# Selective-scan kernel: GpSimd's read-out of step 17 moved to step 7, and given to VectorE in the four batches with expert rows

## Chip, cores and metric

One core of one Trainium2 chip runs the whole program. The metric is the device time of one execution in microseconds (us), smaller is better. All data is fp32.

## What is computed

Eight sequences of 512 rows with 256 features go through four sublayers, each followed by a layer norm of `x + sublayer(x)`: a selective state-space layer (Mamba), a layer of 8 experts of which each row takes one, a second Mamba layer, and a feed-forward network made of butterfly matrices. The change touches only the two Mamba layers. Their core, cut from the reference:

```
u     = silu(conv(x) + conv_b)                 # 512 channels, 4 taps along the sequence
delta = softplus(dt_low @ dt_proj_w.T + b)     # dt_low, B, C: columns of u @ x_proj_w.T
dA    = exp(delta[..., None] * A)              # 16 states per channel
dBu   = delta[..., None] * B[:, :, None, :] * u[..., None]
h     = dA * h + dBu                           # along the 512 positions
y     = einsum('bdn,bn->bd', h, C)             # read-out: times C, summed over 16 states
out   = (y + u * D) * silu(z) @ out_proj_w.T
```

## The kernel before

**Batches and steps.** The two Mamba layers are 16 batches in a row: batches 0 to 7 are the eight sequences in the first layer, 8 to 15 the same in the second, with the expert layer between 7 and 8. A batch is 32 steps. A step holds 32 channels times 4 state groups on the 128 partitions, and two states of 512 positions each, so every elementwise instruction is 128x1024. Steps 0 to 7 belong to channel block 0, 8 to 15 to block 1, and so on (four blocks of 8 steps); each four steps form a group whose products are summed together.

**One step on the engines.**
- ScalarE (`decays`, L841 and L843) writes the decays exp(delta*A) into one of two halves of `ring` in PSUM, for step s into half s % 2. It may write those of step s+2 only once step s has been read out by VectorE, or, where GpSimd reads step s out, once its scan is done (the scan then writes into `dbu`, not into `ring`).
- GpSimd (`input_terms`, L595) writes the input terms into one of six buffers `dbu`. It works up to five steps ahead.
- VectorE (`scan`, L1477) runs the recurrence of the step.
- The read-out multiplies the result by C and writes `prod` (eight buffers). VectorE does it right behind its scan (`read_out`, L1487). In the steps that `by_pool` names, GpSimd does it (`read_out`, L607), in its own order: the read-out of step t stands behind the input terms of step t+5.
- TensorE (`state_sum`, L1208, with L1204 for `u * D` at every second group) sums the products of the four steps of group n. It waits for all four, those of VectorE and those of GpSimd, with `prod_made` and `pool_prod`.

**The order of the rest is written out by hand.** Beside the steps of one batch, the projections and the convolution of the next one are made, at step numbers held in the tables `PE_AT`, `ACT_AT`, `DVE_AT` and `POOL_AT`. Every engine runs its own list in order, and at a step number its own step work comes first. What bears on the change:
- On TensorE, group n is summed at step 4n+5. At step 8 stands the convolution of channel block 0 (L1132), at step 9 the sum of group 1 (steps 4 to 7) and then the convolution of block 1, at step 10 in batches 2 to 7 the gate logits of an earlier sequence (L1259), at step 11 the projections of x for blocks 2 and 3 (L1121), at step 13 the sum of group 2 and the convolution of block 2, at step 14 that of block 3.
- On ScalarE, behind the decays of steps 10, 11, 15 and 16, the convolution results of blocks 0, 1, 2 and 3 are taken out of PSUM (`take_conv`, L782); each waits for TensorE. Behind the decays of step 16 stand also the silu of z (L819, with a table load) and that of u (L787), so that the exponential's table is loaded anew for step 17.
- On GpSimd, two instructions (L562, L565) for one channel block of delta and delta*u stand ahead of the input terms of steps 1, 8, 15 and 28. In batches 8 to 10 four indirect gathers (L675) stand ahead of those of step 14.
- In batches 8 to 11, four of the second layer, the rows of the experts are added (`add_weighed`) and normalised between the steps 5 and 8 on VectorE and ScalarE. The last batch of a layer (7 and 15) prepares no next one; batch 15 starts the feed-forward network of the first sequence instead.

The rule for who reads out, before (L93, L292 to L293, with `Q = 4`):

```
POOL_READ = (1,)
def by_pool(t):
    return t % Q in POOL_READ
```

So GpSimd reads out steps 1, 5, 9, 13, 17, 21, 25 and 29 of each batch. The wait that sums stand behind (`state_sum`):

```
last = STEPS * g + Q * n + Q - 1
pe.wait_ge(prod_made, dve_reads(last))
pe.wait_ge(pool_prod, pool_reads(last))
```

Of the kernel before, what the change touches and what calls it, by code (L numbers as in the profile page):

```python
# [16 lines left out]
def build(nc, hbm, out):  # L17
    P = 128
    B, L, D = hbm["L0_x"].shape
# [19 lines left out]
    Q, DL = 4, 32  # L39
# [3 lines left out]
    with ctx:  # L43
# [46 lines left out]
        STEPS = GROUPS * Q  # L90
        DBU = 6
        PRODS = 2 * Q
        POOL_READ = (1,)  # L93
        SUM_LAG = 2
        with ExitStack() as own:
            def sb1(name, shape, dt=FP32):
# [176 lines left out]
        EARLY = 4  # L273
# [16 lines left out]
            return xT[:, f - 4, :] if f < 6 else g_cols[:, f - 6, :]  # L290

        def by_pool(t):  # L292
            return t % Q in POOL_READ  # L293

        def conv_count(g, c):

# [1173 lines left out]
        def _(dve):  # L1470
            def scan(g, s):

                dve.wait_ge(dA_ready, STEPS * g + s + 1)
                dve.wait_ge(dbu_made, STEPS * g + s + 1)
                t = STEPS * g + s
                decay, term = flat(ring[:, s % 2, :, :]), flat(dbu[:, t % DBU, :, :])
                nc.vector.tensor_tensor_scan(out=term if by_pool(t) else decay, data0=decay, data1=term, initial=0.0,  # L1477
                                             op0=ALU.mult, op1=ALU.add).then_inc(scan_done, 1)

            def read_out(g, s):  # L1480

                c, j = s // (PAIRS * Q), s // Q % PAIRS
                dve.wait_ge(scan_done, STEPS * g + s + 1)
                if c == 0:
                    dve.wait_ge(rows_loaded[1][j], 16 * Q * (g + 1))
                ge(dve, y_summed, (STEPS * g + s - PRODS) // Q + 1)
                nc.vector.tensor_tensor(out=prod[:, s % PRODS, :, :], in0=ring[:, s % 2, :, :],  # L1487
                                        in1=rows_bc[:, 1, 2 * j:2 * j + 2, :], op=ALU.mult).then_inc(prod_made, 1)
# [61 lines left out]
            def mamba(lay):  # L1550
                g = lay * B
# [23 lines left out]
                for b in range(B):  # L1575
                    g = b + lay * B
                    for s in range(STEPS):
                        scan(g, s)
                        if not by_pool(s):
                            read_out(g, s)  # L1580
                        for c in range(C):
                            if s == DVE_AT["gate"][c]:
                                if c < C - 1:
                                    gate(g, c)
                                elif b:
                                    gate(g - 1, c)
                        if lay and b == B - 1:
                            for j in range(2):
                                if s == DVE_AT["ffn"][j]:
                                    add_network(0, j)  # L1590
                        if b:
                            if s == DVE_AT["stats"]:
                                dve.wait_ge(out_ps, 2 * g)
                                ge(dve, norm_done, norm_no("mamba", lay, b - 1))
                                norm_stats(b - 1, norm_no("mamba", lay, b - 1))
                        for p in range(2):
                            if lay and s == DVE_AT["expert"][p] and b + EARLY < B:
                                add_weighed(b + EARLY, p)
                        if lay and s == DVE_AT["expert"][1] and b + EARLY < B:
                            dve.wait_ge(y_added, 2 * (b + 1))  # L1600
                            dve.wait_ge(norm_done, norm_no("expert", 0, b + EARLY))
                            norm_stats(b + EARLY, norm_no("expert", 0, b + EARLY))
# [246 lines left out]
```

## Time and profile before

| | us |
|---|---|
| median of 3 runs | 2530.14 |
| lowest and highest | 2524.78, 2530.82 |
| the profiled execution: its own time | 2524.06 |
| its span in the trace | 2522.3 |
| busy VectorE (DVE), share of the span | 1841.8, 73% |
| busy GpSimd (POOL) | 1873.6, 74% |
| busy TensorE (PE) | 1840.9, 73% |
| busy ScalarE (ACT) | 1346.0, 53% |
| mean granted TensorE clock | 0.849 |

The span is what the trace covers; the execution's own time is 1.8 us longer. In the trace a batch of the steady part starts every 108.9 us; the first layer's batches run from 49 us, the expert layer lies between the two, the second layer's batches run from 1408 to 2298 us. Engines are named as the profile names them: PE is TensorE, DVE VectorE, ACT ScalarE, POOL GpSimd, SP the queue that issues most DMAs. In a row of the timeline the first number is the start in us from the span's start, the second how long the row's instructions took together, xN how many they are, and the bracket the idle time of the engine ahead of it with what ended it.

### The profile page before, as it was taken

Reading aid. Unit: us, or ns where it says so; the run is one execution under the profiler, and the core shown is the slowest. Engines: PE = TensorE matmul, PEld = TensorE weight load, DVE = VectorE, ACT = ScalarE, POOL = GpSimd, SP = SyncE. Lnnn points to the kernel's source line nnn. Section 1 sums busy time; section 2 is a strip of 40 time slices with the busy share of each in tenths; the row PEclk is TensorE's granted clock in tenths of the full one; section 3 lists DMA queues with packets and bytes.
Section 4 is the critical chain, followed back from the end, with each engine's and each line's share of the span. In section 5 each row is a group of like instructions: output and inputs, shape, how many; then the busy total and the mean of one; then the engine's idle time right before and its main releaser. Section 6 shows DMA issues by size and latency. Waiting matters only on the chain. (4 is left out here: it accounts for less than half of the span.)

```text
span 2522.3 us, 27968 instructions
## 1 busy us (share of the span) xinstructions
PE 1840.9 (73%) x8792; PEld 906.2 (36%) x8792; DVE 1841.8 (73%) x1448; ACT 1346.0 (53%) x2495; POOL 1873.6 (74%) x1018
## 2 busy tenths in 40 slices
PE   6757767686676450999997667676767767676998
PEld 2112222232222130888884112222122222243665
DVE  4999999999999964000024889899999999996222
ACT  5757666675666520222232575766657576673232
POOL 3999999999999936980003899999999999992000
PEclk9888979888887665999998878787888878798999
DMA  6664545536454415796652545354363545540000
GB/s 179 172 159 98 126 104 119 125 94 142 110 134 101 101 45 196 256 316 186 200 162 73 146 102 129 90 133 116 87 154 90 126 101 135 125 113 34 34 33 26
DMA packets 193234, 313.39 MB, mean 124 GB/s; under 512 B 32065, under 2 KB 83649, under 8 KB 190802
## 3 DMA queue, kind: packets, MB, share of 16 engines
q1 hardware_dynamic: 186866, 284.56, 43.8%
q0 software_dynamic: 6240, 27.27, 3.0%
q8 instruction: 62, 1.02, 0.2%
q14 instruction: 66, 0.54, 0.1%
HBM read 251.99 MB, written 56.10 MB: 122 GB/s over the span
## 5 line engine op out<-in xcount | busy, mean ns | idle before, releaser
L595 POOL TENSOR_TENSOR dbu<-du_rep,rows_bc 128x1024 f32<-128x1024 f32 x512 | 1192.1, 2355 | 87.3 <-DVE du_rep L1531 38.6
L1477 DVE TENSOR_TENSOR_SCAN ring<-ring,dbu 128x1024 f32<-128x1024 f32 x384 | 876.3, 2282 | 20.4 <-ACT ring L843 20.4
L843 ACT ACTIVATE ring<-delta_rep,a_neg 128x512 f32<-128x512 f32 (+1 forms) x1024 | 658.4, 674 | 0.6
L1487 DVE TENSOR_TENSOR prod<-ring,rows_bc 128x1024 f32<-128x1024 f32 x384 | 469.9, 1224 | 13.2
L1208 PE MATMUL y<-prod,stack 128*32 128x512 f32 x2048 | 323.7, 762 | 100.3 <-POOL prod L607 67.8
L841 ACT ACTIVATE ring<-zero_col 128x1 f32<-128x1 f32 x512 | 87.4, 171 | 571.1 <-DVE prod L1487 522.4
L1477 DVE TENSOR_TENSOR_SCAN dbu<-ring,dbu 128x1024 f32<-128x1024 f32 x128 | 291.8, 2280 | 48.5 <-ACT ring L843 45.5
L607 POOL TENSOR_TENSOR prod<-dbu,rows_bc 128x1024 f32<-128x1024 f32 x128 | 301.1, 2352 | 20.9 <-DVE dbu L1477 20.9
L1204 PE MATMUL y<-u,skip 32*32 32x512 f32 x512 | 103.8, 894 | 220.8 <-DVE prod L1487 200.0
L1687 DVE TENSOR_TENSOR yt<-pj,b 128x512 f32<-128x512 f32 x23 | 15.9, 691 | 329.4 <-PE pj L1372 329.4
L1132 PE MATMUL pj<-xs,taps 32*32 32x509 f32 (+3 forms) x1792 | 202.1, 593 | 11.1 <-ACT xs L775 11.1
L1160 PE MATMUL pj<-xT,w_in 128*128 128x512 f32 x256 | 145.2, 720 | 82.3 <-ACT x L852 58.6
L675 POOL DMA_INDIRECT yg<-y_sorted,dest x32 | 32.4, 1013 | 217.3 <-DMA y_sorted<-yt 208.8
L1208 PEld LDWEIGHTS y<-prod,stack 128*32 128x32 f32 x2048 | 64.2, 129 | 348.6 <-issue 284.2
L550 POOL TENSOR_SCALAR ve<-mv 128x4 f32<-128x4 f32 x32 | 7.3, 227 | 238.0 <-DVE mv L1776 171.6
L1372 PE MATMUL pj<-w,hid 128*128 128x256 f32 x736 | 162.7, 379 | 0.0
L1372 PEld LDWEIGHTS pj<-w,hid 128*128 128x128 f32 x736 | 138.1, 190 | 17.9
L1121 PE MATMUL pj<-xT,w_in 128*128 128x512 f32 x224 | 115.9, 663 | 35.0 <-ACT xT L739 33.5
L982 ACT ACTIVATE hid<-ring,b 128x256 f32<-128x256 f32 x92 | 38.6, 471 | 167.9 <-PE ring L1359 167.9
L1179 PE MATMUL pj<-w_out,yz 128*128 128x256 f32 x512 | 121.2, 380 | 0.0
L1148 PE MATMUL pj<-xd_row,w_dt 16*128 16x512 f32 (+1 forms) x112 | 80.2, 851 | 56.0 <-ACT delta L801 46.1
L1160 PEld LDWEIGHTS pj<-xT,w_in 128*128 128x128 f32 x256 | 56.5, 233 | 176.7 <-issue 135.7
(219 smaller groups left out, 2517.6 us busy)
## 6 DMA issues: line engine op xcount, KB each, us to landing
delta_rep<-chunk_scratch SPq DMA_DIRECT2D x248, 256.0 KB, 4.6
du_rep<-chunk_scratch SPq DMA_DIRECT2D x248, 256.0 KB, 7.4
w<-in_W SPq DMA_DIRECT2D x46, 1024.0 KB, 5.7
rows_bc<-xdbl_scratch SPq DMA_DIRECT2D x256, 128.0 KB, 2.9
chunk_scratch<-delta SPq DMA_DIRECT2D x62, 256.0 KB, 2.1
chunk_scratch<-du SPq DMA_DIRECT2D x62, 256.0 KB, 2.4
bf_w<-in_up_w POOLq DMA_DIRECT2D x7, 1024.0 KB, 7.1
bf_w<-in_down_w POOLq DMA_DIRECT2D x7, 1024.0 KB, 8.4
```

Source lines behind the costliest of these rows:

```text
L595: nc.gpsimd.tensor_tensor(out=dbu[:, t % DBU, :, :], in0=du_rep[:, c % 2, i:i + 1, :].broadcast_to([P, 2, L]), in1=rows_bc[:, 0, 2 * j:2 * ...
L607: nc.gpsimd.tensor_tensor(out=prod[:, t % PRODS, :, :], in0=dbu[:, t % DBU, :, :], in1=rows_bc[:, 1, 2 * j:2 * j + 2, :], op=ALU.mult).the ...
L843: a = nc.scalar.activation(ring[:, s % 2, i, i:L], delta_rep[:, c % 2, q, i:L], ACT.Exp, scale=a_neg[:, c, q, 2 * j + i:2 * j + i + 1])
L1121: i = nc.tensor.matmul(pj[:, c % 2, :], w_in[:, k, c * P:(c + 1) * P], xT[:, k, :], start=(k == 0), stop=(k == K - 1))
L1132: i = nc.tensor.matmul(pj[rows, c % 2, k:L], taps[rows, c, PAD - k, :], xs[rows, c % 2, 0:L - k], start=(k == 0), stop=(k == PAD), tile_po ...
L1160: i = nc.tensor.matmul(pj[:, c % 2, :], w_in[:, k, DI + c * P:DI + (c + 1) * P], xT[:, k, :], start=(k == 0), stop=(k == K - 1))
L1179: m = nc.tensor.matmul(bank, half(yz, g)[:, c, i * P:(i + 1) * P], w_out[:, c, :], start=False, stop=(c == C - 1))
L1204: nc.tensor.matmul(y[rows, c % 2, :], skip[rows, c, :], half(u, g)[rows, c, :], start=True, stop=False, tile_position=(DL * q, DL * q))
L1208: m = nc.tensor.matmul(y[DL * q:DL * (q + 1), c % 2, :], stack[:, :], prod[:, (Q * n + q) % PRODS, i, :], start=False, stop=(j == PAIRS - ...
L1372: m = nc.tensor.matmul(banks[6 + s][:, r * D:(r + 1) * D], hid[:, f, r * P:(r + 1) * P], w2[:, s, f, :], start=(f == 0), stop=(f == FB - 1))
L1477: nc.vector.tensor_tensor_scan(out=term if by_pool(t) else decay, data0=decay, data1=term, initial=0.0, op0=ALU.mult, op1=ALU.add).then_in ...
L1487: nc.vector.tensor_tensor(out=prod[:, s % PRODS, :, :], in0=ring[:, s % 2, :, :], in1=rows_bc[:, 1, 2 * j:2 * j + 2, :], op=ALU.mult).then ...
```

## The change

```
-        POOL_READ = (1,)
+        POOL_READ, POOL_READ_FEW = (1, 5, 7, 9, 13, 21, 25, 29), (1, 5, 9, 13, 21, 25, 29)
...
         def by_pool(t):
-            return t % Q in POOL_READ
+            return t % STEPS in (POOL_READ_FEW if B <= t // STEPS < 2 * B - EARLY else POOL_READ)
...
                         scan(g, s)
-                        if not by_pool(s):
+                        if not by_pool(STEPS * g + s):
                             read_out(g, s)
```

The steps that GpSimd reads out are now a list of step numbers in the batch (`STEPS = 32`, `B = 8`, `EARLY = 4`). In twelve batches step 7 takes the place of step 17. In batches 8 to 11 neither is GpSimd's: seven steps are left to it, and VectorE reads out 25 instead of 24. All waits follow from `by_pool`: the counts of `prod_made` and `pool_prod`, where the scan writes, what ScalarE waits for, and which buffer of `dbu` comes free when.

GpSimd's list in the second batch (batch 1), where the products are called prod and the input terms dbu; before, from the delta rows of channel block 2 at step 8 to the read-out of step 17:

```order
L562 TENSOR_TENSOR delta<-delta,du 128x512
L565 TENSOR_TENSOR du<-delta,u 128x512
L595 TENSOR_TENSOR dbu<-du_rep,rows_bc 128x1024 x3
L607 TENSOR_TENSOR prod<-dbu,rows_bc 128x1024
L595 TENSOR_TENSOR dbu<-du_rep,rows_bc 128x1024 x4
L607 TENSOR_TENSOR prod<-dbu,rows_bc 128x1024
L562 TENSOR_TENSOR delta<-delta,du 128x512
L565 TENSOR_TENSOR du<-delta,u 128x512
L595 TENSOR_TENSOR dbu<-du_rep,rows_bc 128x1024 x4
L607 TENSOR_TENSOR prod<-dbu,rows_bc 128x1024
L595 TENSOR_TENSOR dbu<-du_rep,rows_bc 128x1024 x4
L607 TENSOR_TENSOR prod<-dbu,rows_bc 128x1024
```

The same stretch of the changed kernel:

```order
L562 TENSOR_TENSOR delta<-delta,du 128x512
L565 TENSOR_TENSOR du<-delta,u 128x512
L595 TENSOR_TENSOR dbu<-du_rep,rows_bc 128x1024 x3
L607 TENSOR_TENSOR prod<-dbu,rows_bc 128x1024
L595 TENSOR_TENSOR dbu<-du_rep,rows_bc 128x1024 x2
L607 TENSOR_TENSOR prod<-dbu,rows_bc 128x1024
L595 TENSOR_TENSOR dbu<-du_rep,rows_bc 128x1024 x2
L607 TENSOR_TENSOR prod<-dbu,rows_bc 128x1024
L562 TENSOR_TENSOR delta<-delta,du 128x512
L565 TENSOR_TENSOR du<-delta,u 128x512
L595 TENSOR_TENSOR dbu<-du_rep,rows_bc 128x1024 x4
L607 TENSOR_TENSOR prod<-dbu,rows_bc 128x1024
```

The read-outs are, in order, those of steps 5, 9, 13 and 17 before, and 5, 7, 9 and 13 now: the one of step 7 stands behind the input terms of step 12, and the one of step 9 comes one read-out later than it did.

TensorE's list is the same in both. Its piece from the sum of group 1 on, in the second batch, with what each row waits for:

```order
L1208 MATMUL y<-prod,stack 32x512 [waits pool_prod,prod_made]
L1208 MATMUL y<-prod,stack 32x512 x7
L1132 MATMUL pj<-xs,taps 32x512 [waits xin_sb,taps_made]
L1132 MATMUL pj<-xs,taps 32x512 x3
L1132 MATMUL pj<-xs,taps 32x511 x4
L1132 MATMUL pj<-xs,taps 32x510 x4
L1132 MATMUL pj<-xs,taps 32x509 x4
L1121 MATMUL pj<-xT,w_in 128x512 [waits conv_sb,xT_sb]
```

Nothing moved here; what changed is the number that the first row waits for in `pool_prod`, since that now counts the read-out of step 7.

## Rows read from the trace of the kernel before

**Rows 1.** The page's first part: busy time, share of the span, instructions.

```profile
PE 1840.9 (73%) x8792; PEld 906.2 (36%) x8792; DVE 1841.8 (73%) x1448; ACT 1346.0 (53%) x2495; POOL 1873.6 (74%) x1018
```

**Rows 2.** Groups by line: busy us, mean ns of one, idle us before and what ended it.

```profile
L607 POOL TENSOR_TENSOR prod<-dbu,rows_bc 128x1024 f32<-128x1024 f32 x128 | 301.1, 2352 | 20.9 <-DVE dbu L1477 20.9
...
L1477 DVE TENSOR_TENSOR_SCAN dbu<-ring,dbu 128x1024 f32<-128x1024 f32 x128 | 291.8, 2280 | 48.5 <-ACT ring L843 45.5 <-POOL dbu L595 3.0
```

**Rows 3.** Timeline of VectorE in batch 2, scans 11, 12, 17 and 18.

```profile
299.70 2.29 DVE L1477 TENSOR_TENSOR_SCAN ring<-ring,dbu 128x1024 f32<-128x1024 f32 x1
...
303.16 2.29 DVE L1477 TENSOR_TENSOR_SCAN ring<-ring,dbu 128x1024 f32<-128x1024 f32 x1
...
322.27 2.29 DVE L1477 TENSOR_TENSOR_SCAN dbu<-ring,dbu 128x1024 f32<-128x1024 f32 x1 [3.00 <-ACT ring L843]
324.48 2.27 DVE L1477 TENSOR_TENSOR_SCAN ring<-ring,dbu 128x1024 f32<-128x1024 f32 x1
```

**Rows 4.** Timeline of GpSimd in batch 2: read-out of step 5, terms 11 to 14.

```profile
288.71 2.35 POOL L607 TENSOR_TENSOR prod<-dbu,rows_bc 128x1024 f32<-128x1024 f32 x1
291.21 9.30 POOL L595 TENSOR_TENSOR dbu<-du_rep,rows_bc 128x1024 f32<-128x1024 f32 x4
```

**Rows 5.** Timeline of TensorE in batch 2, from the sum of group 1 on.

```profile
292.91 1.92 PE L1208 MATMUL y<-prod,stack 128*32 128x512 f32 x16
294.77 3.63 PE L1132 MATMUL pj<-xs,taps 32*32 32x512 f32 x32
298.32 1.95 PE L1259 MATMUL y<-gate_w,yg 128*128 128x8 f32 x16
300.13 3.68 PE L1121 MATMUL pj<-xT,w_in 128*128 128x512 f32 x8
...
304.73 1.92 PE L1208 MATMUL y<-prod,stack 128*32 128x512 f32 x16
306.59 7.05 PE L1132 MATMUL pj<-xs,taps 32*32 32x512 f32 x64
317.11 3.25 PE L1208 MATMUL y<-prod,stack 128*32 128x512 f32 x16 [3.47 <-POOL prod L607]
```

**Rows 6.** Timeline of ScalarE in batch 2: convolution result of block 1; decays of step 16.

```profile
298.46 0.69 ACT L782 ACTIVATE u<-pj,chan 128x512 f32<-128x512 f32 x1 [0.42 <-PE pj L1132]
...
312.45 0.17 ACT L841 ACTIVATE ring<-zero_col 128x1 f32<-128x1 f32 x1 [1.45 <-DVE prod L1487]
312.56 1.28 ACT L843 ACTIVATE ring<-delta_rep,a_neg 128x512 f32<-128x512 f32 x2
```

**Rows 7.** Stretches of batch 2: start:end, length, busy us per engine, granted clock (PEclk).

```profile
300.00:316.00 16.00, 13.63 (x99) 4.02 (x98) 15.86 (x10) 10.70 (x21) 15.92 (x9) 1.00 0.37 96
316.00:320.00 4.00, 2.89 (x16) 0.68 (x16) 3.24 (x2) 3.96 (x5) 3.86 (x3) 0.57 1.06 215
```

**Rows 8.** Timelines of batch 8: read-out 9, sum, convolution result 2, scan 17.

```profile
1449.08 2.36 POOL L607 TENSOR_TENSOR prod<-dbu,rows_bc 128x1024 f32<-128x1024 f32 x1
...
1453.39 3.43 PE L1208 MATMUL y<-prod,stack 128*32 128x512 f32 x16
...
1460.45 0.69 ACT L782 ACTIVATE u<-pj,chan 128x512 f32<-128x512 f32 x1 [4.32 <-PE pj L1132]
...
1470.86 2.29 DVE L1477 TENSOR_TENSOR_SCAN dbu<-ring,dbu 128x1024 f32<-128x1024 f32 x1 [4.84 <-ACT ring L843]
```

**Rows 9.** Timeline of GpSimd, terms 11 to 14 of batch 12 and batch 14.

```profile
1889.12 9.30 POOL L595 TENSOR_TENSOR dbu<-du_rep,rows_bc 128x1024 f32<-128x1024 f32 x4
...
2108.43 9.32 POOL L595 TENSOR_TENSOR dbu<-du_rep,rows_bc 128x1024 f32<-128x1024 f32 x4
```

**Rows 10.** Timeline of VectorE, scan 12 of batch 12 and batch 14.

```profile
1900.60 2.29 DVE L1477 TENSOR_TENSOR_SCAN ring<-ring,dbu 128x1024 f32<-128x1024 f32 x1
...
2118.62 2.29 DVE L1477 TENSOR_TENSOR_SCAN ring<-ring,dbu 128x1024 f32<-128x1024 f32 x1
```

**Rows 11.** TensorE's L1132: ns of one, least, median and most; first and last start.

```profile
L1132 PE MATMUL pj<-xs,taps x1792: 584/586/1056, 73.3 to 2129.5; 32*32 32x512 f32 x50, 32*32 32x511 f32 x50, 32*32 32x510 f32 x50, 32*32 32x509 f32 x50
```

## The prediction, made before the changed kernel ran

> **What bounds the kernel now.** I read the busy shares first. VectorE and GpSimd are both busy for about 73% of the span [rows 1], and the rest of their time lies mostly in the expert layer and the last layer, which the change leaves alone. So the shares do not say which of the two sets the pace of a Mamba batch. The idle time of VectorE's scans does: ahead of the scans that write dbu it sat idle 48.5 us, of which 45.5 were ended by ScalarE's decays and only 3.0 by GpSimd's input terms [rows 2]. GpSimd's input terms are practically always there in time. VectorE sets the pace, and what stops it is ScalarE.
>
> The timeline of batch 2 shows where. A step with a read-out takes VectorE 3.46 us (scan 11 to scan 12, 299.70 to 303.16), one without takes 2.21 (322.27 to 324.48), and scan 17 starts after a stop of 3.00 us [rows 3]. That stop is ScalarE's long piece behind the decays of step 16: the decays end at 312.56 + 1.28 = 313.84 [rows 6], scan 17 starts at 322.27 [rows 3], so the piece is 8.4 us long. It moves with VectorE: the decays of step 16 were released by VectorE's read-out of step 14, after 1.45 us of idling [rows 6].
>
> ScalarE has no such margin against TensorE. Its take of the convolution result of block 1 stands between the decays of steps 11 and 12, and it already waited 0.42 us for TensorE there [rows 6]. On TensorE that convolution (3.63 us from 294.77) stands right behind the sum of group 1 [rows 5]. That sum started at 292.91. It needed GpSimd's read-out of step 5, which ended at 288.71 + 2.35 = 291.06 [rows 4], and so did not wait for it.
>
> **The change, part by part.** *What VectorE does.* In twelve batches it loses the read-out of step 7 and gains that of step 17: 1.25 us (3.46 - 2.21) off and 1.25 us on. In four batches it gains one: 4 x 1.25 = 5.0 us. That lies on the path, since VectorE sets the pace. GpSimd's four dropped read-outs of 2.35 us [rows 2] count for nothing, since VectorE hardly ever waits for GpSimd; if that cover were gone they would be worth 9.4 us (a rival below).
>
> *What the moved read-out delays.* GpSimd does the read-out of step 7 behind the input terms of step 12. In batch 2 the terms 11 to 14 start at 291.21 and take 9.30 us [rows 4], so two of them end after 4.65 us, and the read-out after 7.0 us, at 298.2. The sum of group 1 now waits for that, 5.3 us longer than it did, and everything behind it in TensorE's list waits too. The convolution of block 1 is next, and ScalarE waits for it ahead of the decays of step 12.
>
> *What the sum then takes.* It took 1.92 us where TensorE had been busy, and 3.25 us after 3.47 us of idling [rows 5]. The granted clock tells why: 1.00 from 300 to 316 us and 0.57 from 316 to 320 [rows 7], thus for most of that stretch the lower of its two levels, 1.2 GHz in place of 2.4. Batch 8 has nearly my case: GpSimd's read-out of step 9 is late there behind the gathers, TensorE idles, and the sum takes 3.43 us [rows 8]. I take 3.4.
>
> The Trainium skill's page "TensorE: Matmul & The Clock Gate" (section "Why this matters for your kernels") says that an idle gap of TensorE between bursts of matmuls puts it back to half rate. At exactly half the rate the sum would take 3.8 us in place of 3.4, and eleven batches would cost some 4 us more; the trace has the shorter time.
>
> *Scan 12.* From the end of the read-out of step 7: sum 3.4, convolution 3.6 [rows 5], hand-over 0.1, take 0.7, decays 1.4 [rows 6], together 9.2 us. Scan 12 starts 7.0 + 9.2 = 16.2 us after GpSimd's terms 11 in each batch:
> - batch 2: 291.21 + 16.2 = 307.4 against 303.16 [rows 3, 4], 4.3 us later
> - batch 12: 1889.12 + 16.2 = 1905.3 against 1900.60, 4.7 us later [rows 9, 10]
> - batch 14: 2108.43 + 16.2 = 2124.6 against 2118.62, 6.0 us later [rows 9, 10].
>
> Since VectorE has shed 1.25 us by then, its stop in batch 2 is 5.5 us long.
>
> *Scan 17.* Does ScalarE make that up before step 17? Its long piece starts behind the read-out of step 14, and VectorE's work between scans 12 and 14 is as long as before, so the stop of 3.0 us stays whole. In batches 0, 1, 12, 13 and 14 the delay of scan 12 is passed on unchanged. In batches 2 to 6 it grows. From the end of the convolution of block 1 (305.2) TensorE has the gate logits, the two projections and the sum of group 2 ahead: 8.3 us from 298.32 to 306.59 [rows 5], then 3.5 for half of the double convolution (7.05). ScalarE takes the result of block 2 at 317.1, makes the decays of step 16 by 319.3, and its piece of 8.4 us ends at 327.7. Passed on unchanged it would be 322.27 + 4.3 = 326.6. So 1.1 us come on top; I count 1.0.
>
> *Sum.* The read-out of step 17 adds its 1.25 us behind that stop.
> - Batches 2 to 6: 4.3 + 1.0 + 1.25 = 6.55 us, five times: 33 us.
> - Batches 0, 1, 12, 13, 14: the mean of 4.7 and 6.0, and 1.25, 6.6 us, five times: 33 us.
> - Batches 8 to 11: 5 us.
> - Batch 15: the first part of the feed-forward network stands in the convolution's place and feeds ScalarE the same way. No row prices it under the change; the nearest are the 4.7 + 1.25 of batch 12 above and, if ScalarE were not held there, 0. I take 6, as its structure is that of batch 12.
> - Batch 7 prepares no next batch, so nobody waits behind the sum: 0. What hides the late sum there is that VectorE needs none of it before scan 17; without that cover it would cost as batch 12.
>
> Together 77 us. GpSimd's input terms 13 to 17 also come 2.35 us later than they did, but VectorE comes to them 4 us later, so they stop nobody.
>
> Against the profiled execution's own 2524.06 us that makes 2601, against the median 2530.14, 6 us above it, 2607. I forecast the middle, **2604 us**, 2.9% slower.
>
> *Bounds.* Below: the eleven sums at full clock (1.5 us each off) and no extra microsecond in batches 2 to 6 leave 77 - 16.5 - 5 = 55 us, 2582. Above: the convolution at the lower clock as well. Its slowest matmul took 1056 ns against a median of 586 [rows 11], which makes 3.6 us into 6.5, so 2.9 more in eleven batches, 32 us: 2636.
>
> **A row that speaks for it.** Batch 8 shows the same mechanism once, with group 2. GpSimd's read-out of step 9 ends at 1449.08 + 2.36 = 1451.44, ScalarE gets the convolution result 9.0 us later, having idled 4.32 us, and scan 17 stops for 4.84 us [rows 8] where batch 2 stops for 3.00.
>
> **The rivals.**
> - *ScalarE makes it up (slower, but by less).* If its piece behind step 16 did not move with VectorE, the delay of scan 12 would shrink the stop of 3.0 us: 4.3 - 3.0 + 1.25 = 2.55 five times, 3.6 five times, 3 in batch 15 and 5 in the expert batches, 39 us, **2566 us**. Against it: the 1.45 us for which ScalarE waited for VectorE there [rows 6]. Chance 0.06.
> - *Nobody waits for the late sum (no change that can be seen).* If GpSimd ran far enough ahead to read out step 7 by 291.1 us, or ScalarE had the convolution from elsewhere, only the 5 us of the expert batches would remain: **2532 us**. For it: a sum of TensorE can be late without harm, as the one at 317.11 that idled 3.47 us for GpSimd's product [rows 5]. Against it: GpSimd's rows stand back to back from 288.71 on [rows 4], so it cannot be earlier. Chance 0.05.
> - *GpSimd sets the pace (faster).* It is the busiest of the four by the page, 1873.6 us against VectorE's 1841.8 [rows 1]. The place is the scans of batches 8 to 11, the price 4 x 2.35 = 9.4 us off, **2518 us** against 2527, the middle of the two times above. It decides once VectorE waits for input terms in those batches for at least as long as its extra read-outs take, 5 us. Against it stand the 3.0 us in all that dbu's scans waited for GpSimd [rows 2]. The Trainium skill's page "Perfetto Trace Analysis" (section "Identifying the Most-Contended Engine") says to improve the engine with the highest occupancy first, which here is GpSimd; by that rule this rival would be the forecast, and the waits of rows 2 disagree. Chance 0.03.
>
> That the change does not do what it says is excluded by the order of its instructions: GpSimd's list has the read-out of step 7 behind two of the terms, and VectorE's has one read-out more in four batches.
>
> **How the numbers follow.** The forecast has a chance of 0.86. Its own range is 2582 to 2636. I widen it to **2568 to 2640**, nearly down to the first rival, for sizes that I took from one or two batches. What a measurement can tell from no change is 0.3%, 7.6 us. Faster by more than that: 0.03. Within it: 0.05. Slower: 0.92.
>
> **What would show it right or wrong.** In the changed profile, batch 2 should have GpSimd's third read-out end some 5 us after the place where TensorE's sum of group 1 stood, and TensorE idle that long ahead of the sum, which then takes about 3.4 us. ScalarE's take of the result of block 1 should have idled about 7 us for TensorE. VectorE should stop ahead of scan 12 for 5 to 7 us and ahead of scan 17 for 3 to 4.5. A steady batch should be 115 to 116.5 us long in place of 108.9, and batch 7 unchanged. I am wrong if VectorE has no stop at scan 12, if the sum starts within 1 us of the read-out of step 6, or if the stop at scan 17 shrinks by what scan 12 lost.

## The result and the profile after

The changed kernel took **2609.74 us** in the median (2608.18 to 2613.27), the kernel before beside it 2530.48. The ratio is 1.0326, 95% interval 1.0314 to 1.0338: 79 us slower. The profiled executions took 2608.18 and 2524.06 us, 84 us apart.

The page's first part, as [rows 1]:

```profile
PE 1859.7 (71%) x8792; PEld 911.3 (35%) x8792; DVE 1847.9 (71%) x1452; ACT 1344.2 (52%) x2495; POOL 1866.5 (72%) x1014
```

VectorE is busy for 6 us more, GpSimd for 7 less, and TensorE for 19 more with the same instructions. None of that makes 84 us; the rest is waiting. The groups by line say where. The scans that write `ring` are those of the steps that VectorE reads out. They and the sums of TensorE, before:

```profile
L1477 DVE TENSOR_TENSOR_SCAN ring<-ring,dbu 128x1024 f32<-128x1024 f32 x384 | 876.3, 2282 | 20.4 <-ACT ring L843 20.4
...
L1208 PE MATMUL y<-prod,stack 128*32 128x512 f32 x2048 | 323.7, 762 | 100.3 <-POOL prod L607 67.8
```

and after:

```profile
L1477 DVE TENSOR_TENSOR_SCAN ring<-ring,dbu 128x1024 f32<-128x1024 f32 x388 | 885.9, 2283 | 142.6 <-ACT ring L843 142.5
...
L1477 DVE TENSOR_TENSOR_SCAN dbu<-ring,dbu 128x1024 f32<-128x1024 f32 x124 | 282.5, 2279 | 0.3 <-ACT ring L843 0.3
...
L1208 PE MATMUL y<-prod,stack 128*32 128x512 f32 x2048 | 326.1, 767 | 142.4 <-POOL prod L607 99.6 <-DVE prod L1487 42.8
```

VectorE idles 142.6 us ahead of scans that write `ring`, where it idled 20.4 before. ScalarE ended all but 0.1 of the 142.6. The scans that write `dbu`, which had 48.5 us before [rows 2], have 0.3, since step 17, where the long stop is, is no longer one of them. Together the scans have 142.9 us of idle time against 68.9: 74 of the 84 us. TensorE's sums idle 99.6 us for GpSimd's products, 67.8 before.

**Batch 2, engine by engine.** It starts at 279.6 us here and at 264.9 before. VectorE around scans 12 and 17 (the bracket is the idle time ahead), as [rows 3]:

```profile
313.15 2.29 DVE L1477 TENSOR_TENSOR_SCAN ring<-ring,dbu 128x1024 f32<-128x1024 f32 x1
315.48 1.22 DVE L1487 TENSOR_TENSOR prod<-ring,rows_bc 128x1024 f32<-128x1024 f32 x1
322.91 2.30 DVE L1477 TENSOR_TENSOR_SCAN ring<-ring,dbu 128x1024 f32<-128x1024 f32 x1 [6.21 <-ACT ring L843]
...
343.13 2.30 DVE L1477 TENSOR_TENSOR_SCAN ring<-ring,dbu 128x1024 f32<-128x1024 f32 x1 [4.09 <-ACT ring L843]
```

There is a new stop of 6.21 us at scan 12, and the one at scan 17 has grown from 3.00 to 4.09. Follow it back. ScalarE's take of the convolution result of block 1, as [rows 6]:

```profile
320.91 0.69 ACT L782 ACTIVATE u<-pj,chan 128x512 f32<-128x512 f32 x1 [9.42 <-PE pj L1132]
```

ScalarE sat idle 9.42 us for TensorE. TensorE from the sum of group 1 on, as [rows 5]:

```profile
313.09 3.64 PE L1208 MATMUL y<-prod,stack 128*32 128x512 f32 x16 [5.38 <-POOL prod L607]
316.66 4.17 PE L1132 MATMUL pj<-xs,taps 32*32 32x512 f32 x32
320.76 1.95 PE L1259 MATMUL y<-gate_w,yg 128*128 128x8 f32 x16
322.57 3.68 PE L1121 MATMUL pj<-xT,w_in 128*128 128x512 f32 x8
```

It idled 5.38 us for GpSimd's product, and then both the sum and the convolution behind it took longer than before. GpSimd, as [rows 4]:

```profile
303.51 2.34 POOL L607 TENSOR_TENSOR prod<-dbu,rows_bc 128x1024 f32<-128x1024 f32 x1
305.99 4.66 POOL L595 TENSOR_TENSOR dbu<-du_rep,rows_bc 128x1024 f32<-128x1024 f32 x2
310.61 2.34 POOL L607 TENSOR_TENSOR prod<-dbu,rows_bc 128x1024 f32<-128x1024 f32 x1
313.09 4.66 POOL L595 TENSOR_TENSOR dbu<-du_rep,rows_bc 128x1024 f32<-128x1024 f32 x2
```

The read-outs are those of steps 5 and 7. That of step 7 ends at 312.95, and the sum starts at 313.09. GpSimd does not idle in between, so the product cannot come sooner in this order. The granted clock over the sum and over the convolution, as [rows 7]:

```profile
312.90:316.70 3.80, 3.61 (x20) 0.71 (x22) 3.76 (x3) 0.00 (x0) 3.66 (x3) 0.50 0.00 0
316.70:320.80 4.10, 4.10 (x36) 0.96 (x33) 0.00 (x0) 0.00 (x0) 4.10 (x3) 0.86 0.00 2
```

It was 0.50 through the sum, the lower level of 1.2 GHz, and 0.86 over the convolution. The Trainium skill's "TensorE: Matmul & The Clock Gate" (section "Why this matters for your kernels") says that an idle gap puts TensorE back to half rate. The granted clock agrees; the sum took 3.64 us against 1.92 [rows 5].

**Where the 84 us lie.** Each batch's length in us, before and after, from its first scan to that of the next batch (batch 15: to the end of its last scan), from the traces:

| batches | before | after | more, together |
|---|---|---|---|
| 2 to 6 | 108.9 each | 115.6 to 116.5 | 36.4 |
| 0, 1, 12, 13, 14 | 106.6 to 109.3 | 113.5 to 116.3 | 34.1 |
| 8, 9, 10, 11 | 112.4, 115.7, 114.1, 111.9 | 113.6, 115.6, 115.2, 113.2 | 3.5 |
| 15 | 108.4 | 114.1 | 5.7 |
| 7, with the expert layer behind it | 599.0 | 600.1 | 1.1 |

The remaining 3 us lie ahead of the first batch and behind the last. Differences of a microsecond or two in one batch are not all the change's: batch 8 took 113.6 us here, and 111.4 and 112.0 in two kernels below (e1, e5) whose engines have the same list in it.

### The profile page after: what moved, and what is told of

The parts are those of the page before. It is cut to its first block and busy times, and to the rows that moved or that the text cites. A ratio compares the mean times of both kernels' runs of the same rounds, so it can differ in the third digit from the quotient of the medians.

```text
span 2606.3 us, 27968 instructions
## 1 busy us (share of the span) xinstructions
PE 1859.7 (71%) x8792; PEld 911.3 (35%) x8792; DVE 1847.9 (71%) x1452; ACT 1344.2 (52%) x2495; POOL 1866.5 (72%) x1014
## 5 line engine op out<-in xcount | busy, mean ns | idle before, releaser
L1477 DVE TENSOR_TENSOR_SCAN ring<-ring,dbu 128x1024 f32<-128x1024 f32 x388 | 885.9, 2283 | 142.6 <-ACT ring L843 142.5
L1208 PE MATMUL y<-prod,stack 128*32 128x512 f32 x2048 | 326.1, 767 | 142.4 <-POOL prod L607 99.6
L607 POOL TENSOR_TENSOR prod<-dbu,rows_bc 128x1024 f32<-128x1024 f32 x124 | 291.4, 2350 | 39.7 <-DVE dbu L1477 39.7
L1477 DVE TENSOR_TENSOR_SCAN dbu<-ring,dbu 128x1024 f32<-128x1024 f32 x124 | 282.5, 2279 | 0.3 <-ACT ring L843 0.3
L1132 PE MATMUL pj<-xs,taps 32*32 32x509 f32 (+3 forms) x1792 | 204.9, 600 | 16.2 <-ACT xs L775 16.2
```

Source lines behind the costliest of these rows:

```text
L607: nc.gpsimd.tensor_tensor(out=prod[:, t % PRODS, :, :], in0=dbu[:, t % DBU, :, :], in1=rows_bc[:, 1, 2 * j:2 * j + 2, :], op=ALU.mult).the ...
L1132: i = nc.tensor.matmul(pj[rows, c % 2, k:L], taps[rows, c, PAD - k, :], xs[rows, c % 2, 0:L - k], start=(k == 0), stop=(k == PAD), tile_po ...
L1208: m = nc.tensor.matmul(y[DL * q:DL * (q + 1), c % 2, :], stack[:, :], prod[:, (Q * n + q) % PRODS, i, :], start=False, stop=(j == PAIRS - ...
```

## The experiments

The ratios and the microseconds that are given or gained below are against runs of the kernel before that were made beside each experiment; their medians are 2525.9 to 2527.2. The changed kernel lay 79.3 us above its own.

**The parts apart.** Two kernels split the change: one only takes step 17 from GpSimd, the other only gives it step 7.

```
e1:  POOL_READ = POOL_READ_FEW = (1, 5, 9, 13, 21, 25, 29)
e2:  POOL_READ = (1, 5, 7, 9, 13, 17, 21, 25, 29)
     POOL_READ_FEW = (1, 5, 9, 13, 17, 21, 25, 29)
```

> GpSimd reads out seven steps in all sixteen batches (17 is VectorE's, 7 stays VectorE's). My theory (the products of group 1 come late, nothing else of size): each batch gets one VectorE read-out more, 1.25 us, and no new stop at scan 12; 16 x 1.25 = 20 us on 2530, so about 2549, a steady batch 110.1 us, the stop at scan 17 still 3.0. Rival 'taking step 17 off GpSimd is what costs' expects it near the changed kernel, 2605 to 2610. Rival 'GpSimd sets the pace' expects 2530 or less, as GpSimd sheds 16 x 2.35 us.

> GpSimd reads out step 7 in the twelve batches and keeps step 17 in all sixteen. My theory: the late sum of group 1 stops VectorE at scan 12 by about 6 us as in the changed kernel, while VectorE saves 1.25 us in sixteen batches against it: 2610 - 20 = 2590, a steady batch of 114.5 to 115.5 us. Rival 'GpSimd's load is the trouble' expects this one, with nine read-outs on GpSimd, to be slower than the changed kernel, above 2620, with VectorE waiting for input terms. Rival 'the two halves cancel' expects 2530.

Measured: e1 2546.69 us, ratio 1.0075 (1.0058 to 1.0091); e2 2590.81, ratio 1.0253 (1.0235 to 1.0270). Both as expected. In e1 a steady batch is 110.16 us long (1.3 more), with the stop at scan 17 exactly as before and none at scan 12. VectorE's stop in the middle of batch 2 of e1:

```profile
327.69 2.30 DVE L1477 TENSOR_TENSOR_SCAN ring<-ring,dbu 128x1024 f32<-128x1024 f32 x1 [3.00 <-ACT ring L843]
```

In e2 the stops at scan 12 are there (5.2 to 7.3 us). The two parts nearly add: 19.5 us for the sixteen read-outs that VectorE has more in e1, and 63.7 for the one that GpSimd has more at step 7 in e2, although VectorE has twelve fewer there. That is 83 us against the 79.3 of the changed kernel.

e1 also settles the rival in which GpSimd sets the pace: GpSimd lost 16 read-outs, and the kernel became slower by 19.5 us. The page "Perfetto Trace Analysis" of the Trainium skill (section "Identifying the Most-Contended Engine") would have the engine of the highest occupancy improved first, here GpSimd by 1873.6 us against 1841.8 [rows 1]. These runs disagree: the waits named the engine, the shares did not.

**Is it the sum's place in TensorE's list?** The product stays late, and the late sum is put behind the convolution of block 1, so that nobody waits behind it for that.

```
+    late = b < B - 1 and s == 9
-    if t >= STEPS * lay * B and t % Q == 0:
+    if t >= STEPS * lay * B and t % Q == 0 and not late:
...
             for c in range(C):
                 if s == PE_AT["conv"][c]:
                     conv(g + 1, c)
+            if late:
+                state_sum(g, 1)
```

> The changed kernel, with TensorE's sum of group 1 placed behind the convolution of block 1 at step 9 instead of ahead of it, in the fourteen batches that prepare a next one; GpSimd's order as in the changed kernel. My theory (the harm is only that the convolution stands behind the late sum): the stop at scan 12 is gone, what is left is 5 us in the expert batches, 6 in batch 15 and 1 in batch 7, so about 2541, a steady batch 109 to 109.5 us. If the late products hurt by another way (buffers of prod, input terms 2.35 us later at steps 13 to 16), it stays above 2570. Point to watch: the projections and gate logits behind the moved sum still come some 3 us later than in the kernel before, which could keep a stop at scan 17 of up to 4 us (then 2550).

Measured: 2566.23 us, ratio 1.0142 (1.0111 to 1.0174). The stop at scan 12 is gone, which shows that the position of the sum ahead of the convolution caused it. But 40 us came back, not the 60 to 69 expected, and the four runs lie far apart (2557.5 to 2575.5; the trace is of the slowest). VectorE's stops in the middle of batch 3, which starts at 387.0:

```profile
428.35 2.29 DVE L1480 TENSOR_TENSOR_SCAN dbu<-ring,dbu 128x1024 f32<-128x1024 f32 x1 [0.82 <-ACT ring L843]
...
432.29 2.30 DVE L1480 TENSOR_TENSOR_SCAN ring<-ring,dbu 128x1024 f32<-128x1024 f32 x1 [1.65 <-ACT ring L843]
...
447.21 2.30 DVE L1480 TENSOR_TENSOR_SCAN ring<-ring,dbu 128x1024 f32<-128x1024 f32 x1 [4.44 <-ACT ring L843]
```

The scans are those of steps 13, 14 and 17. The expectation had named the gate logits and projections that now stand behind the late sum, but only for scan 17. They cost most, and not the same in each batch: batches 2 to 5, which have gate logits, are 4.1 to 7.1 us longer than before, batch 6, which has them too, 1.7, and batches 0, 1 and 12 to 14, which have none, 1.7 to 2.3. The sums of batches 2 and 6, and the granted clock over sum, gate logits and projections:

```profile
305.03 3.01 PE L1208 MATMUL y<-prod,stack 128*32 128x512 f32 x16 [2.12 <-DVE prod L1490]
...
764.93 1.92 PE L1208 MATMUL y<-prod,stack 128*32 128x512 f32 x16 [2.04 <-POOL prod L607]
```

```profile
305.00:317.30 12.30, 12.27 (x44) 6.36 (x44) 9.15 (x6) 3.47 (x8) 12.19 (x7) 0.58 0.12 45
764.90:772.20 7.30, 7.27 (x40) 3.72 (x40) 7.23 (x6) 3.47 (x8) 7.27 (x4) 1.00 0.00 0
```

The list is the same and the idle time ahead is about the same, but the clock was 0.58 in one and 1.00 in the other, and the stretch took 12.3 us against 7.3. What is left in the batches without gate logits is a longer stop at scan 17 (4.4 to 4.9 us): the read-out of step 9 is late as well.

**Is it GpSimd's order?** Here GpSimd reads step 7 as soon as its scan allows, behind the input terms of step 10 instead of 12.

```
-    if t >= STEPS * lay * B and by_pool(t):
+    if t >= STEPS * lay * B and by_pool(t) and t % STEPS != 7:
         read_out(t)
+    if s == 10 and by_pool(STEPS * g + 7):
+        read_out(STEPS * g + 7)
```

> The changed kernel, with GpSimd's read-out of step 7 placed behind the input terms of step 10, right behind its read-out of step 5, instead of behind those of step 12. GpSimd does the same work in another order. My theory: the product of step 7 is there at about 28.9 us of the batch instead of 33.5, the sum of group 1 used to start at 28.1, so scan 12 has no stop; 5 us in the expert batches and about 1 us elsewhere remain: 2535 to 2540. If GpSimd's reading step 7 is harmful in itself, wherever it stands, it stays near 2610. Input terms 11 and 12 come 2.35 us later; if that stops VectorE, scans 11 or 12 wait for GpSimd, up to 12 x 1 us more.

Measured: 2550.57 us, ratio 1.0094 (1.0077 to 1.0111), 11 to 16 us above the expectation; 56 of the 79 us came back. The stop at scan 12 is gone but for 1.1 us in one batch and 0.3 in another. What is left stands at scan 17: 4.0 to 4.9 us instead of 3.00 in the first layer and in batches 12 to 14. In batch 3, which starts at 380.1, the chain is short. GpSimd's read-out of step 9 (ahead of the delta rows of block 3), TensorE's sum of group 2 and the double convolution, ScalarE's take of block 2, VectorE's scan 17:

```profile
418.16 2.36 POOL L607 TENSOR_TENSOR prod<-dbu,rows_bc 128x1024 f32<-128x1024 f32 x1
```

```profile
421.61 1.92 PE L1210 MATMUL y<-prod,stack 128*32 128x512 f32 x16
423.47 7.05 PE L1134 MATMUL pj<-xs,taps 32*32 32x512 f32 x64
```

```profile
427.16 0.69 ACT L784 ACTIVATE u<-pj,chan 128x512 f32<-128x512 f32 x1 [2.80 <-PE pj L1134]
```

```profile
437.57 2.30 DVE L1479 TENSOR_TENSOR_SCAN ring<-ring,dbu 128x1024 f32<-128x1024 f32 x1 [4.32 <-ACT ring L845]
```

The read-out of step 9 ends 40.4 us into the batch, where it ended 38.3 into it in the kernel before, whose batch 3 starts at 373.7:

```profile
409.69 2.37 POOL L607 TENSOR_TENSOR prod<-dbu,rows_bc 128x1024 f32<-128x1024 f32 x1
```

One extra read-out of 2.35 us ahead of it moves it, with everything that waits on it. So an added read-out delays not one product but all later ones of GpSimd, until GpSimd has lead again.

**Both sums out of the way.** With the changed read-outs, the sum of group 1 now stands behind convolution 1 and the gate logits, and the sum of group 2 behind the convolution of block 3.

```
+    if s == 11 or t >= STEPS * lay * B and t % Q == 0 and s not in (9, 13):
+        state_sum(*((g, 1) if s == 11 else (t // STEPS, t % STEPS // Q)))
...
+    if s == (14 if b < B - 1 else 13):
+        state_sum(g, 2)
```

> The changed kernel, with both sums off the way: that of group 1 at step 11 (behind the convolution of block 1 and the gate logits, ahead of the projections) and that of group 2 behind the convolution of block 3 at step 14. Theory after the last four runs: a late product of GpSimd (step 7 at 33.5 us of the batch, and step 9 2.3 us later than before) costs time only through the projection work behind the sums. With that work ahead of them the stops at scans 12 to 14 are gone and that at scan 17 is back at 3.0 us; the twelve batches take 108.9 us again. Batches 8 to 10, whose sum of group 2 is late behind the gathers, gain about 2 us each, which pays for VectorE's four more read-outs: 2525 to 2531. If a stop of 4 us or more stays at scan 17, or scans wait for GpSimd's terms, the theory lacks something: 2540 and more.

Measured: 2541.60 us, ratio 1.0068 (1.0054 to 1.0082). Of the 79 us, 64 are gone without a change to who reads what. The stops at scan 17 are back at 3.00. The expected 2525 to 2531 was missed: the batches of the trace are together 13.8 us longer than before. Of these, 9.2 us lie in batches 0 to 6 and 12 to 14, in part because the delay has moved on once more, to the next sum. TensorE and ScalarE in batch 3, which starts at 375.4, the sum of group 3 and the take of the `x_dbl` row (L793):

```profile
430.83 3.64 PE L1208 MATMUL y<-prod,stack 128*32 128x512 f32 x16 [6.05 <-POOL prod L607]
```

```profile
439.12 0.59 ACT L793 ACTIVATE xd_row<-pj 48x512 f32<-48x512 f32 x1 [6.29 <-PE pj L1139]
```

VectorE then stops at scan 19 for 1.86 us in this batch and for 0.2 to 1.7 in four others. There are also stops at scan 14 of 0.5 to 2.4 us in batches 1, 13 and 14, which are not explained here. Batch 15 has a stop of 4.45 us at scan 8 and is 112.0 us long against 108.4. ScalarE waits there for the feed-forward network's first matmuls on TensorE. They are, in e7 and in the kernel before:

```profile
2220.48 8.80 PE L1230 MATMUL pj<-xs,f_up 128*128 128x512 f32 x16 [3.58 <-DMA f_up<-up_dense]
```

```profile
2209.21 7.10 PE L1230 MATMUL pj<-xs,f_up 128*128 128x512 f32 x16 [2.99 <-DMA f_up<-up_dense]
```

They waited for a DMA and then ran at a granted clock of 0.81 against 1.00. Kernels without the moved read-out have the same 8.80 us (e1, e8), so this is not the work of the late product.

**How much of it is the clock?** Matmuls whose results nobody uses fill TensorE's idle time ahead of the sum of group 1, in the changed kernel. They are extra work; everything else is as it was.

```
+    if s == 9 and b < B - 1 and by_pool(STEPS * g + 7):
+        pe.wait_ge(xin_sb, conv_count(g + 1, 1))
+        for k in range(9):        # range(5) in the second kernel
+            nc.tensor.matmul(pj[:, 1, :], ident[:, :], half(u, g)[:, k % C, :], start=True, stop=True)
```

> The changed kernel, with nine matmuls of 128x512 without use (4.1 us) on TensorE ahead of the sum of group 1, in the eleven batches where that sum waits for GpSimd and a next batch is prepared; they write a bank that the convolution overwrites. They fill the 5.3 us of idling. Theory 'the lower clock is a part of the price': the sum takes 1.9 us again instead of 3.6 and the convolution behind it 3.6 instead of 4.2, so the stop at scan 12 shrinks by 2.2 us in ten or eleven batches: 2610 - 23 = 2587. Rival 'the clock has no part in it': 2610 or, if the added work ends after GpSimd's product, slower by up to 5 us.

Measured: 2607.37 us, ratio 1.0329 (1.0315 to 1.0343), the time of the changed kernel. This run decides nothing by its time. TensorE in its batch 2, the nine matmuls and what follows:

```profile
305.99 7.99 PE L1284 MATMUL pj<-u,ident 128*128 128x512 f32 x18
313.91 1.92 PE L1208 MATMUL y<-prod,stack 128*32 128x512 f32 x16
315.77 3.63 PE L1132 MATMUL pj<-xs,taps 32*32 32x512 f32 x32
```

Nine matmuls take 8.0 us, not the 4.1 expected, and more than the idle time that they were to fill: GpSimd's product was there at 309.00 + 2.36 = 311.36, and the sum started 2.5 us later. But its sum takes 1.92 us and its convolution 3.63. The gain and the overrun cancel. With five matmuls:

> The changed kernel with five 128x512 matmuls (5 x 0.88 = 4.4 us by the run with nine) on TensorE ahead of the sum of group 1, so that TensorE is busy from 28.1 to 32.5 us of the batch and still free before GpSimd's product comes at 33.4. They compute nothing that is used. Theory (of the gap between the product and VectorE's read-out of step 12, the lower clock after TensorE's idle 5.4 us is 2.3 us: sum 3.6 for 1.9, convolution 4.2 for 3.6): the stop at scan 12 shrinks from 6.3 to 4.0 us, 2.3 x 10 batches, 2587. Rival (the clock has no part): stops as they are, 2610.

Measured: 2584.76 us, ratio 1.0235 (1.0221 to 1.0249), within 3 us of the expectation. TensorE in batch 2, and the granted clock over its convolution:

```profile
302.83 4.56 PE L1284 MATMUL pj<-u,ident 128*128 128x512 f32 x10
308.04 1.92 PE L1208 MATMUL y<-prod,stack 128*32 128x512 f32 x16 [0.65 <-POOL prod L607]
309.89 3.63 PE L1132 MATMUL pj<-xs,taps 32*32 32x512 f32 x32
```

```profile
309.80:313.50 3.70, 3.70 (x37) 0.96 (x33) 2.04 (x2) 0.00 (x0) 3.70 (x3) 1.00 0.02 7
```

The sum still waits for the product, but for 0.65 us instead of 5.38, and runs at the full clock. VectorE's stop at scan 12 shrinks from 6.21 to 3.70 us in this batch, to 3.7 to 4.8 in all ten. The ten stops shrink by 23.7 us together, and the run is 58.7 us above the kernel before in place of 79.3. So some 21 to 24 of the 79 us are the price of the lower clock, and the rest is mostly that of the late product itself.

**Can the stops of the kernel before be used?** If what VectorE gains is swallowed by stops, those are the place to look. Three edits of the kernel before:

```
e6:   DVE_AT gate of block 0 at step 16 instead of 18
e8:   e6, and the sums moved as in e7
e10:  GpSimd reads steps 1, 5, 9, 13, 17, 18, 25, 29 (18 instead of 21)
```

> The kernel before, with VectorE's gate of channel block 0 at step 16 instead of 18. Theory: ScalarE's piece sets when scan 17 starts, so a piece of VectorE's work of 0.6 us put ahead of it lies in the stop of 3.0 us and is free: 16 x 0.6 = 9.6 us off 2528, 2518 to 2520, stop at scan 17 2.4 us. Rival 'VectorE's total sets the pace': no change, 2528.

> The kernel before with both moves, the sums of e7_sums_moved and the gate of block 0 at step 16, and step 17 read out by GpSimd, step 7 by VectorE as before. Theory: batches 8 to 10 lose their stop at scan 16 and 1.8 us of that at scan 17 (2.7, 2.5 and 2.1 us), and each batch 0.6 us by the gate: 2528 - 7 - 9.6 = 2511, faster than both kernels. Rival 'the order of the sums is worth nothing where products are in time, and the gate is paid elsewhere': 2528.

> The kernel before, with GpSimd's read-out of step 21 moved to step 18 (steps 1, 5, 9, 13, 17, 18, 25, 29; the count is the same). Theory (the chain on ScalarE that begins behind the read-out of step 18 sets scan 24): VectorE comes to that read-out's place 1.25 us earlier and what it then reads itself, step 21, falls into the stop at scan 24; 1.0 us a batch off for some 14 batches, 2512. Rival (GpSimd has two read-outs in a row and its product of group 4 or the read-out of step 25 comes late): stops at scan 25 to 32 that are not there before, 2527 to 2545.

Measured: e6 2524.79 us, ratio 0.9999 (0.9990 to 1.0008); e8 2525.93, ratio 0.9999 (0.9990 to 1.0008); e10 2523.45, ratio 0.9989 (0.9980 to 0.9998). All three fell short of what was expected: e6 by 5 to 7 us, e8 by 15, e10 by 11. The kernel before has a second stop in each batch, at scan 24; in its batch 2:

```profile
346.25 2.30 DVE L1477 TENSOR_TENSOR_SCAN ring<-ring,dbu 128x1024 f32<-128x1024 f32 x1 [1.00 <-ACT ring L843]
```

In e6 the 0.60 us went from scan 17 to scan 24. VectorE's stops in batch 3 of e6:

```profile
430.91 2.29 DVE L1477 TENSOR_TENSOR_SCAN dbu<-ring,dbu 128x1024 f32<-128x1024 f32 x1 [2.40 <-ACT ring L843]
...
454.88 2.30 DVE L1477 TENSOR_TENSOR_SCAN ring<-ring,dbu 128x1024 f32<-128x1024 f32 x1 [1.60 <-ACT ring L843]
```

2.40 + 1.60 is the 3.00 + 1.00 of before: scan 24 starts 81.4 us into the batch in both. In e8 batch 8 is 2.7 us shorter, but batches 9 and 10 are 0.5 and 1.2 longer, with stops of 4.5 and 3.7 us at scan 19, since GpSimd's gathers delay the product that the sum of group 3 waits for. In e10 the stop at scan 24 falls from 1.00 only to 0.48. ScalarE's decays of step 23 in batch 2 of the kernel before, which waited for nobody, and in e10, with the table load behind them:

```profile
338.94 0.17 ACT L841 ACTIVATE ring<-zero_col 128x1 f32<-128x1 f32 x1
```

```profile
339.38 0.17 ACT L841 ACTIVATE ring<-zero_col 128x1 f32<-128x1 f32 x1 [0.63 <-DVE prod L1487]
...
340.79 1.28 ACT L810 ACT_TABLE_LOAD   x1
```

In e10 those decays wait 0.63 us for VectorE's read-out of step 21, which is exactly the one given back to it. So a steady batch gets 0.5 us shorter (108.35), not 1.0, and batches 1, 9, 13 and 14 lose as much again, or more, at scan 19.

**The same read-out at another place.** e11 takes one read-out per batch from GpSimd as e1 did, but step 21 instead of 17.

```
-    POOL_READ = (1,)
+    POOL_READ = (1, 5, 9, 13, 17, 25, 29)
```

> The kernel before, with GpSimd reading seven steps in every batch (1, 5, 9, 13, 17, 25, 29): VectorE reads step 21 as well, 1.25 us more a batch, as in the run with seven steps without 17, but at another place. Theory (only what stands ahead of a wait's start counts): step 21 lies between the read-out of step 18 and scan 24, where VectorE stops 1.0 us for ScalarE, so 1.0 of the 1.25 is hidden: 0.25 x 15 = 4, 2530. Rival (VectorE's total sets the time): 1.3 x 15 = 20, 2547, as with step 17 left out.

Measured: 2538.75 us, ratio 1.0050 (1.0036 to 1.0063): 12.7 us slower, between the two theories. The stop ahead of scan 24 of its batch 2:

```profile
348.67 2.30 DVE L1477 TENSOR_TENSOR_SCAN ring<-ring,dbu 128x1024 f32<-128x1024 f32 x1 [0.48 <-ACT ring L843]
```

It hides 0.52 us and not 1.00, for the same reason as in e10. 1.25 - 0.5 is 0.75 us a batch; the steady batches grew by 0.76. The place of a read-out is worth something: e1 cost 19.5 us for the same 16.

**The best version.**

> The kernel before with the read-out of step 21 moved to step 18, and in batches 8 to 11 the sum of group 2 behind the convolution of block 3 and the sum of group 3 behind x_dbl. Theory: the first is worth 14 us, the second takes the stops of batch 8 (4.3 at 17) and of batches 9 and 10 (4.5 and 3.7 at 19) down by 7 us in all: 2505, faster than both kernels. Rival (GpSimd's gathers stay late for something behind: the products of group 4 or the read-outs of 25 and 29): 2512 or above.

```
e10, and
+    held = lay and b < B - EARLY and s in (13, 17)
-    if t >= STEPS * lay * B and t % Q == 0:
+    if t >= STEPS * lay * B and t % Q == 0 and not held:
...
+    if lay and b < B - EARLY and s in (14, 17):     # behind conv and x_dbl
+        state_sum(g, 2 if s == 14 else 3)
```

Measured: 2519.28 us, ratio 0.9972 (0.9963 to 0.9982), the lowest median of all, 0.3% below the kernel before and 14 us short of the expectation. The trace is of the slowest of its ten runs (2525.02), so it overstates what was lost. Batches 8 and 9 are 1.9 and 5.3 us shorter in it than in e10, as meant. Then GpSimd's lead is used up. VectorE in batch 10, scans 15 and 19:

```profile
1681.89 2.30 DVE L1480 TENSOR_TENSOR_SCAN ring<-ring,dbu 128x1024 f32<-128x1024 f32 x1 [2.67 <-POOL dbu L595]
...
1695.73 2.30 DVE L1480 TENSOR_TENSOR_SCAN ring<-ring,dbu 128x1024 f32<-128x1024 f32 x1 [1.53 <-POOL dbu L595]
```

These waits end with GpSimd's input terms, of which the kernel before has hardly any [rows 2]. Batch 12 is 3.5 us longer than in e10: GpSimd's read-out of step 5 ends 30.5 us into it against 26.3, TensorE's sums wait for GpSimd's products and ScalarE waits 5.04 us for the convolution of block 2. Batch 15 is 3.6 us longer too, but that is the DMA and the clock of e7's batch 15 again (4.03 us of waiting, then 10.16 us for the matmuls that took 7.10 before), not GpSimd. In batches 10 to 12 the bottleneck of the third rival, GpSimd, shows for once.

## Why the prediction was right, and where its steps were off

- **VectorE sets the pace, ScalarE stops it.** Right. e1 shows it: 16 read-outs from GpSimd to VectorE cost 19.5 us, 1.22 each, against 1.25 predicted, and a steady batch grew by 1.30. Even the 3.0 us that rows 2 put down to GpSimd are ScalarE's: they are the stop at scan 17 of batch 12, 3.00 us as in the other batches, and ScalarE's decays end there 0.03 us ahead of the scan.
- **The late product reaches scan 12 by way of the sum, the convolution and ScalarE's take.** Right, and shown by two runs that break the chain at different links: e3 (the sum's place) and e4 (GpSimd's order) both remove the stop at scan 12 (but for 1.1 and 0.3 us in two batches of e4). In the changed kernel it is 5.5 to 7.3 us long in its ten batches, where 5 to 7 was expected.
- **The term "scan 12".** Mis-sized. In batch 2 scan 12 comes 43.3 us into the batch against 38.3 before, 5.0 later where 4.3 was predicted. The sum took 3.64 us and not 3.4, the convolution 4.17 and not 3.63. I had kept the convolution at its full-clock time and put the slower one only into the upper bound of the range; e9 shows that both belong to the clock.
- **The stop at scan 17.** Right: 3.00 us in batches 0, 1 and 12 to 14 and 4.09 in 2 to 6, against the 1.0 more that was counted. Scan 17 of batch 2 comes 6.1 us later in the batch than before. With the 1.25 of its read-out that is 7.4 us; the sum had 6.55.
- **ScalarE's idle time.** 9.42 us, not about 7. I forgot that VectorE had shed 1.25 us and thereby let ScalarE go idle that much sooner. Another 0.8 are the sum and the convolution, and the last 0.4 are the rounding of "about 7" and a sum that started 5.5 us later in the batch, not 5.3. No cost hangs on it, since the waiting ends at the same moment.
- **Batches 8 to 11.** Mis-sized: 3.5 us instead of 5. Three batches grew by 1.1 to 1.3, but batch 9 kept its length. Before, VectorE stopped there for 0.79 us at scan 19; now its own read-out of step 17, 1.25 us, lies ahead of that scan and fills the stop (scan 19 starts 70.4 us into the batch, 70.2 before). GpSimd's lighter load is not the reason: in e11 GpSimd has seven read-outs too, but step 17 among them, and the stop is 0.80. The difference of 1.5 us is also no more than single traces differ by in batch 8.
- **Batch 15.** 5.7 us against 6, in part luck, as no row priced it. The new stop at scan 12 is 4.26 us. But the stop at scan 8, ahead of the late product, was 2.58 in place of 0.90, and it lies anywhere between 0.90 and 5.00 in the traces of kernels with and without the change. How much of the 5.7 it makes is open.
- **Batch 7.** 1.1 us against 0, and the reason given for 0 was wrong: somebody does wait behind the sum. The gate logits of an earlier sequence stand behind it, and ScalarE takes them ahead of the decays of step 13. In the changed kernel:

```profile
899.69 0.20 ACT L879 ACTIVATE zero_row<-y 128x32 f32<-128x32 f32 x1 [4.27 <-PE y L1259]
```

  VectorE then stopped for only 0.34 us at scan 13, but for 1.95 in e2 and 2.30 in e5. Most of the rest of the 1.1 us lies behind its last scan and is not explained.
- **The total.** 36.4 + 34.1 + 3.5 + 5.7 + 1.1 = 81 us in the batches against 77 predicted; the prediction had too much in the expert batches and too little in the steady ones. The 3 us outside the batches were not in it. The rival at 2518 is out, as no scan waited for GpSimd's terms, that at 2532 because the late sum was not harmless, and that at 2566 because the stop of scan 17 did not shrink.

What the prediction did not see is what the misses of e3, e4 and e7 share in part: a product that comes late delays all later products of the same engine too. In the changed kernel this lies hidden, since behind the stop at scan 12 VectorE comes 5 us later to the steps that need those products: in batch 3 the read-out of step 13 starts 2.7 us later in the batch than before, and the sum that needs it does not wait. As soon as a run removed that stop, the next link appeared: the read-out of step 9 (e3, e4), then that of step 13 (e7). The other part, the largest in e3, is the clock of the matmuls behind the gap.

## What to carry to other kernels

When work moves onto an engine that runs its list in order, look up who waits for the *position* it is put ahead of, and who waits behind that waiter in its own list: here a read-out of 2.35 us, on an engine whose total hardly mattered, cost 5 us a batch through two other engines. Price a removed stop with the next one already in view, since three edits that freed a wait lost most or all of the gain to a wait some steps later (e6, e8, e10). Before an engine with a thin lead is called harmless, ask what happens to that lead when the others become faster (e12).

## What the runs showed of the hardware

- An idle gap of 5.38 us on TensorE cost more than the gap: the sum behind it took 3.64 us instead of 1.92 at a granted clock of 0.50, and the convolution behind that 4.17 instead of 3.63 at 0.86. With five useless matmuls in the gap and 0.65 us of it left, both took their full-clock times, and the kernel was some 21 us faster for the extra work (e9).
- The same list with nearly the same gap did not get the same clock each time: behind 2.12 us of idle time the clock was 0.58 and three pieces of work took 12.3 us, behind 2.04 us it was 1.00 and they took 7.3 (e3, batches 2 and 6).
- A 128x512 fp32 matmul leaves two records of together 0.9 us: five took 4.56 us (x10), nine 7.99 (x18). The nine therefore ran past the product that they were to wait with.
